# First attention of a two-layer network in fp32: values projected once, head blocks copied, bias and head difference folded into the output weight, buffers doubled

## The chip, the cores and the metric

One NeuronCore of a Trainium2 chip runs the whole program. The metric is the device time of one execution in microseconds (us); several executions are made and their median is given. All arithmetic is fp32.

## What is computed

The network has two layers over 64 sequences of 64 tokens with 256 features. The change touches only the first of the program's eight stages: the conditioning of the input and the first attention, whose result is added to the input.

```python
def _L0_cond_ref(Efou, y, weight):
    ys = y * (1.0 / np.sqrt(np.float32(weight.shape[0])))
    d = jax.lax.rsqrt(jnp.einsum('bi,io->bo', ys * ys, weight * weight) + EPS)
    return jnp.einsum('bsi,io->bso', Efou * ys[:, None, :], weight) * d[:, None, :]

def _L0_attn_ref(x, Wq, bq, Wk, bk, Wv, bv, Wp, bp, lambda_q1, ...):
    q = (x @ Wq.T + bq).reshape(Bb, Nn, H, hd).transpose(0, 2, 1, 3)      # H = 16, hd = 16
    ...                                                                    # k and v alike
    lv = (l1 - l2 + LAMBDA_INIT).mean()                                    # one number from the lambdas
    a1 = softmax(q1 @ k1.T * scale); x1 = a1 @ v1                          # heads 0 to 7
    a2 = softmax(q2 @ k2.T * scale); x2 = a2 @ v2                          # heads 8 to 15
    return jnp.concatenate([x1 - lv * x2, x2], axis=-1) @ Wp.T + bp

x = x + _L0_attn_ref(_L0_cond_ref(x, cond_1024, L0_cond_weight), ...)
x = x + ...                                                                # seven further stages
```

## The kernel before

The program is written engine by engine: in a stage, each engine has its own instruction stream, in the order in which the code emits it, and the streams meet only at semaphores (`Signal`; `done(t, n)` is the n-th signal of a name in turn t, `before(t)` the state ahead of turn t). Stages follow one another behind a barrier. So the order in which the code of one engine stands is the order in which that engine works, and a wait holds all that stands behind it on the same engine.

`stage_attend` (L420) works on tokens in feature-major form (features on partitions). The 4096 tokens are cut into 8 groups of 512 (`GROUPS`, `GT`); a group is 8 sequences, and is worked in 4 tiles of 128 tokens (`TILES`), two sequences each (`BT`). Each engine runs seven groups in a hardware loop and the eighth behind it (`loop`, L452). A group goes like this.

- Modulate: GpSimd scales the group's input by the condition (`scale`, L491), TensorE multiplies by the conditioning weight (`modulate`, L522) into the accumulator banks 6 and 7, VectorE multiplies by the norm into `cT` (`modulated`, L647). `cT` holds every sequence twice side by side, because the value matmul (L541) wants both copies.
- Project: TensorE makes Q and then K (`project`, L530), ScalarE copies them out with their bias (L602).
- Tile by tile: GpSimd builds a block of keys, masked by head (`pool_kblock`, L348, one buffer), TensorE makes the scores of 8 heads at a time for the two halves m = 0, 1 (`pe_scores`, L356), VectorE takes the maximum (L364) and subtracts it (L367) into `p` (one buffer), ScalarE takes the exponential (L372), TensorE transposes the probabilities (`pe_turn`, L380), ScalarE copies them out (`act_turned`, L388), TensorE multiplies them with the values in 16 small matmuls (`pe_heads`, L407; a column of ones beside each head's values gives the sum of the probabilities). VectorE divides by the sums (L654, L656), adds the value bias (L658) and subtracts lv times the second half of the heads from the first (L659). TensorE transposes the finished heads (`back`, L550) and ScalarE copies them to `oT` (L608).
- Values: TensorE makes the values of a tile in four matmuls (L541), one pair for each of the two sequences, from the doubled `cT`, so that every sequence's values stand on both halves of the partitions; VectorE copies them through a mask into `v2` (`dve_values`, L396, one buffer), which leaves zeros where a head pair's other head stands.
- Output: TensorE multiplies `oT` by the output weight (L578) into banks 6 and 7, VectorE adds bias and input (L674).

On TensorE a tile j stands as scores(j), turn(j-1), heads(j-1), values(j), back(j-1). Behind the last tile come the next group's modulate, turn and heads of the last tile between the two projections, back and output. The next group's scores wait for the output's addition, `out`, because both use banks 6 and 7 (L553).

## Time and profile before

| | us |
|---|---|
| median of 3 runs (2897.18 to 2905.53) | 2902.41 |
| profiled execution | 2898.82 |
| span of its profile, first to last instruction | 2897.0 |
| TensorE busy | 2387.0 (82%) |
| VectorE busy | 1525.0 (53%) |
| ScalarE busy | 1120.9 (39%) |
| GpSimd busy | 981.1 (34%) |
| mean granted TensorE clock | 0.921 |

The shares are means over eight stages that have little in common. What a change in the first stage is worth has to be read from the timeline of that stage, and from which wait ends last in it.

### The profile page before, as it was taken

How to read it: one execution, taken by the hardware profiler on the slowest of the kernel's cores; microseconds unless marked ns; L12 is line 12 of the kernel's file. 1: busy time of each engine (PE TensorE's matmuls, PEld its weight loads, DVE VectorE, ACT ScalarE, POOL GpSimd, SP SyncE). 2: the span in 40 equal slices, each digit the busy share in tenths (PEclk: the TensorE clock that was granted, in tenths of full speed). 3: DMA queues.
4: the chain of work that ended last, by engine and by line, in shares of the span. 5: the costliest groups of instructions: out<-in, count | busy, mean ns of one | idle time of the engine just before them, and what ended most of it. 6: DMA issues, size and time to landing. Idle time of an engine off the chain costs nothing. (4 is left out here: it accounts for less than half of the span.)

```text
span 2897.0 us, 38836 instructions
## 1 busy us (share of the span) xinstructions
PE 2387.0 (82%) x12390; PEld 1630.1 (56%) x12390; DVE 1525.0 (53%) x3636; ACT 1120.9 (39%) x2945; POOL 981.1 (34%) x944
## 2 busy tenths in 40 slices
PE   5888887877789649999648887599999998997997
PEld 3445453444457526666425554256565777784876
DVE  3454456566552558888678871665651222233325
ACT  2222224565532115656434433354543333332330
POOL 3342423222225645555335555112110000008244
PEclk9999998888899869999869998799999999988999
DMA  6100000000027820000100000110000100003454
GB/s 222 75 0 0 0 1 0 1 0 0 0 115 248 259 68 1 0 0 0 48 15 15 15 8 2 29 30 15 23 33 0 66 0 0 0 0 113 153 168 149
DMA packets 85593, 135.66 MB, mean 47 GB/s; under 512 B 9186, under 2 KB 71011, under 8 KB 84323
## 3 DMA queue, kind: packets, MB, share of 16 engines
q1 hardware_dynamic: 73186, 100.63, 10.6%
q0 software_dynamic: 12288, 33.57, 3.7%
q8 instruction: 60, 0.98, 0.1%
q14 instruction: 59, 0.48, 0.1%
HBM read 77.41 MB, written 56.75 MB: 46 GB/s over the span
## 5 line engine op out<-in xcount | busy, mean ns | idle before, releaser
L2678 PEld LDWEIGHTS ps<-sb 128*128 128x128 f32 x1536 | 186.4, 191 | 54.6 <-DVE sb L2736 43.4
L348 POOL TENSOR_TENSOR sb<-sb 128x512 f32<-128x512 f32 x128 | 129.4, 1043 | 257.3 <-ACT sb L602 188.3
L2678 PE MATMUL ps<-sb 128*128 128x64 f32 x1536 | 191.8, 275 | 25.9 <-DVE sb L2736 24.1
L2650 POOL COPY sb<-sb 128x512 f32 x16 | 9.8, 611 | 362.6 <-DVE sb L2736 362.6
L1619 POOL TENSOR_TENSOR sb<-sb 128x512 f32<-128x512 f32 x128 | 129.5, 1046 | 6.5 <-ACT sb L1742 6.5
L769 PE MATMUL ps<-sb 128*128 (+1 forms) x192 | 98.7, 676 | 39.1 <-DVE sb L911 26.7
L1989 PE MATMUL ps<-sb 128*128 128x512 f32 x256 | 123.0, 637 | 3.5 <-DVE sb L2161 3.5
L911 DVE TENSOR_TENSOR sb<-ps,sb 128x512 f32<-128x512 f32 x128 | 85.4, 688 | 76.6 <-PE ps L797 52.2
L797 PE MATMUL ps<-sb 64*128 64x256 f32 x512 | 108.8, 461 | 19.0 <-DVE sb L911 18.8
L2662 PE MATMUL ps<-sb 128*128 (+1 forms) x408 | 121.5, 404 | 2.4 <-PEq L2633 2.4
L849 ACT ACTIVATE sb<-sb 128x256 f32<-128x256 f32 x256 | 103.3, 404 | 46.3 <-DVE sb L911 45.4
L2381 PE MATMUL ps<-sb 128*128 128x256 f32 x512 | 113.6, 381 | 6.2 <-ACT sb L2426 6.2
L2376 PE MATMUL ps<-sb 128*128 128x512 f32 x256 | 115.3, 605 | 3.8 <-ACT sb L2421 1.9
L1998 PE MATMUL ps<-sb 128*128 128x256 f32 x512 | 111.9, 379 | 0.8 <-ACT sb L2040 0.8
L2381 PEld LDWEIGHTS ps<-sb 128*128 128x128 f32 x512 | 96.2, 190 | 25.4 <-ACT sb L2426 12.8
L1998 PEld LDWEIGHTS ps<-sb 128*128 128x128 f32 x512 | 97.2, 190 | 17.8 <-issue 3.3
L2277 POOL TENSOR_TENSOR sb<-sb 128x1024 f32<-128x1024 f32 x8 | 18.8, 2350 | 258.1 <-ACT sb L2398 258.1
L2850 POOL DMA_INDIRECT sb<-ys,words x64 | 62.9, 982 | 122.3 <-DMA ys<-sb 56.8
L797 PEld LDWEIGHTS ps<-sb 64*128 64x128 f32 x512 | 78.6, 217 | 40.4 <-DVE sb L911 29.8
L3074 DVE TENSOR_TENSOR sb<-sb 128x512 f32<-128x512 f32 x40 | 32.8, 822 | 122.5 <-ACT sb L3014 122.5
L2728 DVE TENSOR_TENSOR sb<-sb 128x128 f32<-128x128 f32 x64 | 18.7, 293 | 147.9 <-ACT sb L2711 147.9
L1697 PE MATMUL ps<-sb 128*128 128x512 f32 (+1 forms) x256 | 96.1, 522 | 0.0
(422 smaller groups left out, 5872.0 us busy)
## 6 DMA issues: line engine op xcount, KB each, us to landing
sb<-xs SPq DMA_DIRECT2D x80, 256.0 KB, 3.8
ys<-sb SPq DMA_DIRECT2D x80, 256.0 KB, 2.6
xs<-sb SPq DMA_DIRECT2D x20, 512.0 KB, 15.0
sb<-gates SPq DMA_DIRECT2D x32, 256.0 KB, 4.7
sb<-w_exp SPq DMA_DIRECT2D x1, 4616.0 KB, 15.2
sb<-x SPq DMA_DIRECT2D x8, 512.0 KB, 3.9
xr<-sb SPq DMA_DIRECT2D x32, 128.0 KB, 2.9
sb<-xr SPq DMA_DIRECT2D x8, 512.0 KB, 4.4
```

The source lines that it names most:

```text
L348: ins = pool.tensor_tensor(self.kb[:, m, b, :, :], bc(keys(m, b), 1, HH), bc(const(self.core, "head"), 2, NS), ALU.mult)
L769: ins = pe.matmul(core.bank(2 * n + m), w_[:, k, m * P:(m + 1) * P], X[:, k, bass.ds(t * GT, GT)], start=(k == 0), stop=(k == KD - 1))
L797: ins = pe.matmul(core.bank(n)[:, i * D:(i + 1) * D], xeT[RANK * lo:RANK * lo + RANK, r, j * P:(j + 1) * P], VgT[RANK * lo:RANK * lo + RAN ...
L849: ins = act.activation(df[n % 2][:, i, :], df[n % 2][:, i, :], ACT.Square, accum_out=r2[:, j, e:e + 1])
L1619: ins = pool.tensor_tensor(kb[(i - 3) % 2][:, m, b, :, :], bc(qkT[(i - 3) % 2][:, 2 + m, b * NS:(b + 1) * NS], 1, HH), bc(const(core, "hea ...
L1697: ins = pe.matmul(core.bank(bank)[:, 0:hi - lo], uT[(i - 1) % 2][:, k, :], Wqkv[:, k, lo:hi], start=(k == 0), stop=(k == KD - 1))
L1989: ins = pe.matmul(core.bank(4 + m % 4), Wf1[:, k, m * P:(m + 1) * P], uTs[:, k, :], start=(k == 0), stop=(k == KD - 1))
L1998: ins = pe.matmul(core.bank(4 + j)[:, 0:D], f1T[:, m, j * P:(j + 1) * P], Wf2[:, m, :], start=(m == 0), stop=(m == KF - 1))
L2376: ins = pe.matmul(core.bank(4 + m % 4), W1[:, k, m * P:(m + 1) * P], uT1[:, k, :], start=(k == 0), stop=(k == KD - 1))
L2381: ins = pe.matmul(core.bank(4 + j)[:, 0:D], gT[:, m, j * P:(j + 1) * P], W2[:, m, :], start=(m == 0), stop=(m == KF - 1))
L2662: yield lambda n=n, m=m, k=k, dst=dst: pe.matmul(dst, W[n][:, k, m * P:(m + 1) * P], x(k), start=(m == 0 and k == 0), stop=False, skip_gro ...
L2678: ins = pe.matmul(gate(i, n)[:, m, :], W[n][:, KD + k, m * P:(m + 1) * P], x[:, k, :], start=False, stop=(k == KD - 1), skip_group_check=True)
```

## The change

All of it lies in `stage_attend` and in `Attention`, which only this stage uses.

- `cT` holds each sequence once. The values of a tile are two matmuls for both sequences (L541 before), 256 columns, with each sequence on its own half of the partitions.
- ScalarE (`act_low`) and VectorE (`dve_high`) copy head blocks of 64 partitions from there to `v2`: two each per tile, one that stays on its partitions and one that goes to the other half. The rest of `v2` is set to zero once at the start, on GpSimd. `dve_values` and its mask are gone.
- The value bias is no longer added to the heads (it passes through the softmax average unchanged): once, at the start, the output weight times that bias is added to the output bias. The difference of the heads is folded once into the output weight's second half (`folded`). So L658 and L659 are gone.
- Key block, `p` and `v2` have two buffers each.
- K is projected before Q, GpSimd's key block waits for K alone, and the output projection goes to banks 5 and 4, so that the next group's first scores don't wait for `out`; the second tile's do.
- On TensorE a tile stands in a new order: scores(j), back(j-2), turn(j-1), values(j), heads(j-1).
- The bias row's own load is gone (the bias comes with the weights), and the stage has 34 signals instead of 30.

```diff
     def pool_kblock(self, pool, t, j, keys):
-        pool.wait_ge(*self.g["scores"].done(t, 2 * j))
+        self.free(pool, "scores", t, j, 2)
...
-    def dve_values(self, dve, t, j, bank):
...
+    def free(self, eng, sig, t, j, per):
+        eng.wait_ge(*(self.g[sig].done(t, per * (j - 1)) if j >= 2 else self.g[sig].before(t)))
...
+    def block(self, j, bank, b, a):
+        half = slice(NS * a, NS * a + NS)
+        src = self.core.bank(bank)[NS * b:NS * b + NS, 0:D].rearrange("p (h a d) -> p h a d", h=HEADS // 2, a=2)
+        return self.v2[j % 2][b][half, :, a, 0:HD], src[:, :, a, :]
+
+    def act_low(self, act, t, j, bank):
+        self.free(act, "heads", t, j, 1)
+        for a in range(2):
+            ins = act.activation(*self.block(j, bank, 0, a), ACT.Copy)
+        self.g["low"].mark(ins, t)
+
+    def dve_high(self, dve, t, j, bank):
+        self.free(dve, "heads", t, j, 1)
+        for a in range(2):
+            ins = dve.tensor_copy(*self.block(j, bank, 1, a))
+        self.g["high"].mark(ins, t)
...
     def pe_heads(self, pe, t, j):
         pe.wait_ge(*self.g["probs_t"].done(t, 2 * j + 2))
-        pe.wait_ge(*self.g["values"].done(t, j + 1))
+        pe.wait_ge(*self.g["high"].done(t, j + 1))
+        pe.wait_ge(*self.g["low"].done(t, j + 1))
...
                 def main(t, nxt):
-                    pool.wait_ge(*g["qk"].done(t, 2 * KD))
+                    pool.wait_ge(*g["qk"].done(t, KD))
...
                     def values(j):
                         if j:
-                            pe.wait_ge(*g["values"].done(t, j))
-                        for b in range(BT):
-                            s = BT * j + b
-                            for k in range(KD):
-                                ins = pe.matmul(core.bank(2)[:, b * D:(b + 1) * D], cT[:, k, s].rearrange("p a s -> p (a s)"), Wv[:, k, :],
+                            pe.wait_ge(*g["high"].done(t, j))
+                            pe.wait_ge(*g["low"].done(t, j))
+                        for k in range(KD):
+                            ins = pe.matmul(core.bank(VALUES)[:, 0:D], cT[:, k, j * P:(j + 1) * P], Wv[:, k, :], start=(k == 0), stop=(k == KD - 1))
...
-                    pe.wait_ge(*g["out"].before(t))
                     pe.wait_ge(*g["qk"].done(t, 2 * KD))
                     for j in range(TILES):
                         att.pe_scores(pe, t, j, lambda m, b: qT[:, m, (BT * j + b) * NS:(BT * j + b + 1) * NS])
-                        if j:
+                        if j == 0:
+                            values(0)
+                            pe.wait_ge(*g["out"].before(t))
+                        else:
+                            if j >= 2:
+                                back(j - 2)
                             att.pe_turn(pe, t, j - 1)
+                            values(j)
                             att.pe_heads(pe, t, j - 1)
-                        values(j)
-                        if j:
-                            back(j - 1)
                     last = TILES - 1
+                    back(last - 1)
                     if nxt is not None:
                         pe.wait_ge(*g["shifted"].done(t, 2 * TILES))
-                        modulate(nxt, 6)
+                        modulate(nxt)
                     att.pe_turn(pe, t, last)
                     if nxt is not None:
...
-                        project(nxt, 0)
+                        project(nxt, Wk, K)
                     att.pe_heads(pe, t, last)
                     if nxt is not None:
-                        project(nxt, 1)
+                        project(nxt, Wq, Q)
+                        pe.wait_ge(*g["qk"].done(nxt, KD))
                     back(last)
...
+                pe.wait_ge(*g["folded"].done(0, 1))
+                for m in range(KD):
+                    for k in range(KD):
+                        ins = pe.matmul(core.bank(BACK)[:, m:m + 1], Wp[:, k, m * P:(m + 1) * P], bv[:, k:k + 1], start=(m == 0 and k == 0),
...
                     for j in range(TILES):
                         if j == 0:
                             low(0)
                         if j >= 2:
                             back_t(j - 2)
                         if j:
                             att.act_turned(act, t, j - 1)
                         att.act_exp(act, t, j)
                         if j:
                             low(j)
...
-                        g["link"](dve, dve.tensor_tensor(o, o, bv, ALU.add), t)
-                        g["head_out"].mark(dve.scalar_tensor_tensor(o[:, 0:P], o[:, P:D], neglv, o[:, 0:P], ALU.mult, ALU.add), t)
...
                 modulated(0)
+                g["folded"].mark(dve.scalar_tensor_tensor(Wp[:, 1, :], Wp[:, 0, :], neglv, Wp[:, 1, :], ALU.mult, ALU.add), 0)
+                dve.wait_ge(*g["pbias"].done(0, 1))
+                g["bias"](dve, dve.tensor_tensor(bp, core.bank(BACK)[:, 0:KD], bp, ALU.add), 0)
```

Three places show what the new order is. The names are the code's lines; `ps` is the accumulator memory and `sb` the working memory, then partitions by elements of the output and a count. First, TensorE in a middle tile. Before (L356 scores, L380 turn, L407 heads, L541 values, L550 back):

```order
L356 MATMUL ps<-sb 64x512 x2
L354 REGISTER_ALU
L356 MATMUL ps<-sb 64x512 x2
L380 MATMUL ps<-sb 128x128 x8
L407 MATMUL ps<-sb 64x34 x16
L541 MATMUL ps<-sb 128x256 x4
L550 MATMUL ps<-sb 128x128 x2
```

And TensorE in the same tile after (L357 scores, L557 back, L380 turn, L549 values, L417 heads):

```order
L357 MATMUL ps<-sb 64x512 x2
L355 REGISTER_ALU
L357 MATMUL ps<-sb 64x512 x2
L557 MATMUL ps<-sb 128x128 x2
L380 MATMUL ps<-sb 128x128 x8
L549 MATMUL ps<-sb 128x256 x2
L417 MATMUL ps<-sb 64x34 x16
```

The back transpose moved from the tile's end to behind the scores (and belongs to an older tile), the values from behind the heads to ahead of them, and two of the four value matmuls are gone.

Second, VectorE behind the subtraction L367 of a middle tile, before (L654 to L659 finish the heads, L396 copies the values):

```order
L654 RECIPROCAL sb<-ps 128x16
L166 REGISTER_ALU
L656 TENSOR_TENSOR sb<-ps,sb 128x256
L658 TENSOR_TENSOR sb<-sb 128x256
L166 REGISTER_ALU
L659 SCALAR_TENSOR_TENSOR sb<-sb 128x128
L669 REGISTER_ALU
L396 TENSOR_TENSOR sb<-ps,sb 128x16x16 x2
```

And after (L405 is `dve_high`, L680 and L682 divide the heads):

```order
L686 REGISTER_ALU
L405 COPY sb<-ps 64x8x16 x2
L680 RECIPROCAL sb<-ps 128x16
L165 REGISTER_ALU
L682 TENSOR_TENSOR sb<-ps,sb 128x256
```

The copies of the values moved ahead of the division, became half as tall, and two operations are gone.

Third, ScalarE from one tile's exponentials to the next tile's copies of the turned probabilities, before (L372 exponential, L608 copy of the transposed heads, L388 copies of the turned probabilities):

```order
L372 ACTIVATE sb<-sb 128x512
L606 REGISTER_ALU
L607 ISA
L608 ACTIVATE sb<-ps 128x2x128
L388 ACTIVATE sb<-ps 128x512 x2
```

And after (L399 is `act_low`, L627 the copy of the transposed heads):

```order
L372 ACTIVATE sb<-sb 128x512
L630 REGISTER_ALU
L399 ACTIVATE sb<-ps 64x8x16 x2
L626 ISA
L627 ACTIVATE sb<-ps 128x2x128
L388 ACTIVATE sb<-ps 128x512 x2
```

Two small copies came in between the exponentials and the copy of the heads.

## Rows read from the trace of the kernel before

**Rows 1.** Busy time by engine in one group (window, length, engines, clock, DMA, GB/s).

```profile
core 0: us, PE busy (x) PEld busy (x) DVE busy (x) ACT busy (x) POOL busy (x), PEclk, DMA share, GB/s
93.80:144.20 50.40, 42.14 (x264) 24.77 (x264) 24.82 (x44) 13.22 (x24) 18.36 (x18) 1.00 0.00 0
```

**Rows 2.** Timeline of a middle tile (start, length, engine, line, operation, [idle <-releaser]).

```profile
108.80 1.94 PE L356 MATMUL ps<-sb 128*64 128x512 f32 x8
110.67 1.09 PE L380 MATMUL ps<-sb 128*128 128x128 f32 x8
112.50 1.85 PE L407 MATMUL ps<-sb 128*64 128x34 f32 x32 [0.74 <-ACT sb L388]
114.28 1.99 PE L541 MATMUL ps<-sb 128*128 128x256 f32 x8
...
114.75 0.42 DVE L656 TENSOR_TENSOR sb<-ps,sb 128x256 f32<-128x256 f32 x1
...
116.11 0.40 PE L550 MATMUL ps<-sb 128*128 128x128 f32 x2
...
116.44 1.94 PE L356 MATMUL ps<-sb 128*64 128x512 f32 x8
```

**Rows 3.** Timeline of the first tile of the same group.

```profile
93.78 1.94 PE L356 MATMUL ps<-sb 128*64 128x512 f32 x8 [1.23 <-DVE sb L674]
...
95.81 4.04 POOL L348 TENSOR_TENSOR sb<-sb 128x512 f32<-128x512 f32 x4 [3.06 <-PE ps L356]
...
97.27 0.69 DVE L367 TENSOR_TENSOR sb<-ps,sb 128x512 f32<-128x512 f32 x1
...
99.98 1.94 PE L356 MATMUL ps<-sb 128*64 128x512 f32 x8 [2.33 <-POOL sb L348]
```

**Rows 4.** Timeline of the border ahead of that group, from modulate on.

```profile
73.58 3.62 PE L522 MATMUL ps<-sb 128*128 128x512 f32 x8
...
77.35 1.23 DVE L647 TENSOR_TENSOR sb<-ps,sb 128x1024 f32<-128x1024 f32 x1 [0.47 <-PE ps L522]
...
78.72 3.67 PE L530 MATMUL ps<-sb 128*128 128x512 f32 x8 [0.65 <-DVE sb L647]
...
82.33 1.85 PE L407 MATMUL ps<-sb 128*64 128x34 f32 x32
...
84.10 3.70 PE L530 MATMUL ps<-sb 128*128 128x512 f32 x8
...
87.64 0.38 PE L550 MATMUL ps<-sb 128*128 128x128 f32 x2
...
88.86 3.70 PE L578 MATMUL ps<-sb 128*128 128x512 f32 x8 [0.83 <-ACT sb L608]
...
92.71 0.75 DVE L674 SCALAR_TENSOR_TENSOR sb<-ps,sb 128x512 f32 x1 [0.96 <-PE ps L578]
```

**Rows 5.** Timeline of the stage's start, up to the first scores.

```profile
33.16 0.69 ACT L602 ACTIVATE sb<-ps,sb 128x512 f32<-128x512 f32 x1 [1.03 <-PE ps L530]
...
36.60 0.69 ACT L602 ACTIVATE sb<-ps,sb 128x512 f32<-128x512 f32 x1 [1.03 <-PE ps L530]
...
41.63 3.68 PE L356 MATMUL ps<-sb 128*64 128x512 f32 x8 [5.07 <-POOL sb L348]
```

**Rows 6.** Timeline of the last group: its first scores and the stage's last output.

```profile
399.20 1.94 PE L356 MATMUL ps<-sb 128*64 128x512 f32 x8 [0.95 <-DVE sb L674]
...
441.40 0.75 DVE L674 SCALAR_TENSOR_TENSOR sb<-ps,sb 128x512 f32<-128x512 f32 x1 [1.39 <-PE ps L578]
```

**Rows 7.** ScalarE's copy of the transposed heads, all of them (busy, mean ns, idle).

```profile
L608 ACT ACTIVATE sb<-ps 128x256 f32<-128x256 f32 x32 | 12.2, 382 | 66.4 <-PE ps L550 66.4
```

**Rows 8.** Busy time and clock in three stretches, columns as in the first group.

```profile
41.60:49.60 8.00, 6.68 (x18) 3.04 (x18) 3.52 (x6) 1.26 (x2) 4.04 (x4) 0.64 0.38 100
...
194.60:246.60 52.00, 43.80 (x264) 25.04 (x265) 24.77 (x44) 13.22 (x24) 18.36 (x18) 0.97 0.00 0
...
2580.00:2600.00 20.00, 20.00 (x125) 20.00 (x125) 6.27 (x22) 4.82 (x9) 0.00 (x0) 0.67 0.00 1
```

More of the change, by code:

```diff
@@ L425, in stage_attend @@
         bias = lambda i: core.at(W_ATTEND + 2560 + KD * i, KD)
-        bq, bk, bp = (bias(i) for i in range(3))
+        bq, bk, bp, bv = (bias(i) for i in range(4))
         X = core.at(R1, KD, T)
@@ L444, in stage_attend @@
         w2 = core.at(work + 6 * K1 + 128, KD, D)
-        att = Attention(core, g, R3, scores=(6, 7), turned=(0, 1), heads=3)
+        att = Attention(core, g, R3, work + 2 * K1, scores=(6, 7), turned=(0, 1), heads=3)
         tiny = core.at(work + 7 * K1, 64)
@@ L521, in modulate, with project @@
                         for k in range(KD):
[L522 removed]
+                            ins = pe.matmul(core.bank(6 + m), Wc[:, k, m * P:(m + 1) * P], xs[:, k, :], start=(k == 0), stop=(k == KD - 1))
                         ins.then_inc(g["modulated"].sem, 1)
[L525 removed]
+                def project(t, W, banks):
                     pe.wait_ge(*g["cond"].done(t, KD))
@@ L529, in project @@
                         for k in range(KD):
-                            ins = pe.matmul(core.bank(((2, 5), (0, 1))[n][m]), (Wq, Wk)[n][:, k, m * P:(m + 1) * P], cT[:, k, :, 0, :],
-                                            start=(k == 0), stop=(k == KD - 1))
+                            ins = pe.matmul(core.bank(banks[m]), W[:, k, m * P:(m + 1) * P], cT[:, k, :], start=(k == 0), stop=(k == KD - 1))
                         ins.then_inc(g["qkv"].sem, 1)
@@ L597, in _, with project @@
                 g["lam_exp"].mark(act.activation(tiny[:, 32:48], tiny[:, 0:16], ACT.Exp), 0)
-                def project(t, n):
-                    for m in range(KD):
-                        act.wait_ge(*g["qkv"].done(t, KD * n + m + 1))
-                        g["qk"].mark(act.activation((qT, kT)[n][:, m, :], core.bank(((2, 5), (0, 1))[n][m]), ACT.Identity, bias=(bq, bk)[n][:, m:m + 1]), t)
+                def project(t):
+                    for n, (dst, b, banks) in enumerate(((kT, bk, K), (qT, bq, Q))):
+                        for m in range(KD):
+                            act.wait_ge(*g["qkv"].done(t, KD * n + m + 1))
+                            g["qk"].mark(act.activation(dst[:, m, :], core.bank(banks[m]), ACT.Identity, bias=b[:, m:m + 1]), t)
                 def main(t, nxt):
@@ L640, in _ @@
                 dve.wait_ge(*g["droot"].done(0, 1))
-                g["pre_act"].mark(dve.reciprocal(dT, dT), t)
-                dve.wait_ge(*g["pre_act"].done(0, 1))
+                g["pre_act"](dve, dve.reciprocal(dT, dT), t)
                 def modulated(t):
```

142 lines of the change are left out of this document (70 added, 72 removed).

## Prediction, written before the changed kernel was run

> **What bounds the kernel now.** I first cut the span into stages, because the change touches only the first of eight. The stage's last output is written at 441.40 + 0.75 = 442.15 us [rows 6], and the next stage starts its matmuls only after that, so a microsecond saved in the stage is a microsecond of the kernel. The stage repeats eight equal groups. An undisturbed one lasts 50.4 us, with TensorE busy for 42.1 of them, VectorE 24.8, GpSimd 18.4 and ScalarE 13.2, at a granted clock of 1.00 [rows 1]. No engine is full, so I read the timeline of one group for the loop that closes on itself.
>
> In a middle tile (scores start to scores start, 116.44 - 108.80 = 7.64 us [rows 2]) TensorE goes scores 1.87, transposes of the probabilities and the wait for ScalarE's copies of them 1.83 (110.67 to 112.50), head outputs 1.78, values 1.83, then the transpose of the finished heads at 116.11, and the next scores 0.33 later. That transpose waits for VectorE's four operations on the head outputs: it comes 3.61 us after the head matmuls start. The value matmuls lie inside those 3.61 us. So what closes the loop is 1.87 + 1.83 + 3.61 + 0.33 = 7.64, and the values are hidden.
>
> The first tile of a group has another limit: its second scores start 2.33 us late, released by GpSimd's block of keys, which could begin only at 95.81, when the first scores had been read out of the same buffer, and takes 4.04 [rows 3]. Then comes the border between groups: from the modulate matmuls (73.58) through both projections, the last heads and the output projection to the next scores (93.78) it is 20.2 us [rows 3, 4].
>
> **The change part by part.**
>
> Values once. Half of the value matmuls go: about 0.9 us per tile of TensorE time. Alone that is worth nothing in a middle tile, since they lay under VectorE's wait. The same holds for the second buffer of key blocks: GpSimd's 4.04 us fit into 7.64 anyway. Both become useful through the new order.
>
> New order on TensorE. In tile j the transpose of the finished heads now belongs to tile j-2 and stands behind the scores; the values stand between the transposes of the probabilities and the heads. A middle tile is then: scores 1.87; back transposes 0.37 (0.33 here, plus a little for a switch); transposes, values, heads' wait: ScalarE's copies allow the heads 1.83 after the transposes start, and the two matmul pieces need about 0.9 for the transposes, half of 1.83 for the values, and up to 0.2 for going over to the narrow form (the way from K projection to heads is 3.61 [rows 4] where the one from Q projection to a transpose is 87.64 - 84.10 = 3.54), so 1.83 to 2.0, and I take 1.90; heads 1.78. Sum 5.92 against 7.64: 1.72 less. What must hide: VectorE's tile (two maxima and two subtractions at about 0.7 [rows 3], the copies at most 0.76 by ScalarE's price below, reciprocal 0.3 and product 0.42) is some 4.3 us of work and 4.6 to 5.0 with gaps; GpSimd's 4.04; ScalarE's two copies, two exponentials, back copy and the two new small copies about 3.5. All are below 5.92, and by the places of the waits the back transpose has about 1 us to spare on VectorE, the values' copies 2 to 3 us.
>
> Head copies. Each of four copies moves 64 partitions by 128 elements. No row shows that form. ScalarE's nearest is 128 partitions by 256 elements out of the accumulator memory at 0.382 us [rows 7]. I take 0.28 (half of the elements, some fixed part), bound it by 0.1 and 0.38, and none of it is on the path while the covers above hold.
>
> Bias and head difference. VectorE loses two operations per tile. From head matmuls to the product ready is now 114.75 + 0.42 + 0.05 - 112.50 = 2.72 instead of 3.61 [rows 2]; that counts only at the last two tiles of a group. Once at the start, VectorE folds the weights and TensorE does four one-column matmuls for the bias: at most 2 us, under the wait for the first key block, where TensorE sits idle for 5.07 us today [rows 5].
>
> First tile. The first two key blocks are made ahead, since the K projection now comes before Q and there are two buffers. The second scores then wait for VectorE's subtractions of the first: the second half can start 97.27 + 0.69 - 93.78 = 4.2 after the first scores started [rows 3], its half takes 0.94, so the transposes start at 5.15 and the third scores at 5.15 + 1.90 + 1.78 = 8.83. Today they start at 108.80 - 93.78 = 15.02. GpSimd's third block starts about 2.03 after the first scores (as in 95.81 - 93.78) and the fourth is done by about 12.2 (two blocks of 4.04 and the next group's scaling, two operations of the four that make a block, between); the scores that need it come at 14.75.
>
> The border. Scores of tile 3 at 8.83 + 5.92 = 14.75. Its heads (of tile 2) at + 1.87 + 0.37 + 1.90 = 18.89; the back transposes now stand alone before the modulate matmuls and wait the full 2.72, so modulate starts at 21.98 (today 50.4 - 20.2 = 30.2). Modulate to K projection is 78.72 - 73.58 = 5.14; VectorE's product there has half the elements (0.69 instead of 1.23), so 4.60, and the projection starts at 26.58. Then, as today, 3.61 + 1.77 + 3.54 + 1.22 up to the output projection and 3.5 for it [rows 4]: 13.64. Today the next scores wait 1.4 more for the output to be added, since they share its banks; now they do not. Next scores at 40.2: 10.2 us less per group. The key block is not late there: K's second copy (0.69 [rows 5]) ends some 4.4 after the projection's start, GpSimd's first block some 4.3 after that, 5 us before the scores.
>
> Start. Today the key blocks wait for the last of four projection copies (36.60 + 0.69 = 37.29), and the first scores come 41.63 - 37.29 = 4.34 later. With K first they wait for the second copy, which starts at 33.16 now and, behind the shorter product (1.23 - 0.69 = 0.54), at 32.62: 32.62 + 0.69 + 4.34 = 37.65, so first scores at 37.7 instead of 41.63 [rows 5]. One small load less and four more semaphores to clear ahead of the loads lie within 0.6 either way, by estimate; I take zero.
>
> End. First scores of the last group to its last output is 442.15 - 399.20 = 42.95 [rows 6]. Without projections: transposes of tile 3 at 21.98, heads 23.88, back 26.60, output projection at most 1.22 later, its second half read 92.71 - 88.86 = 3.85 after its start plus 0.75: 32.4. That is 10.5 less.
>
> Clock. Seven groups from 41.63 to 399.20 take 357.6, against 7 x 50.4 = 352.8: 4.8 us go to stretches at the lower of the two clock levels (2.4 and 1.2 GHz). The first shows it: granted clock 0.64 from 41.6 to 49.6 [rows 8], after 5.07 idle; others come at second scores behind the 2.33 wait. In the new order no wait of TensorE within a tile is over 1 us, so I expect most of this back, and leave 2 us of it lost (between 0 and 7).
>
> **Sum.** Start 3.9 + seven groups 7 x 10.2 = 71.4 + lost clock 4.8 + end 10.5 = 90.6, less 2 = 88.6 us. The profiled execution has a span of 2897.0 and a time of 2898.8, so 2810 for it; that run lies 3.6 below the median of 2902.4, which becomes 2813.
>
> A rule that speaks against the change: the granted clock was only 0.67 in a stretch in which TensorE was busy all 20 of 20 us [rows 8], so a busy engine alone does not hold it. The Trainium skill, "TensorE: Matmul & The Clock Gate", Part 1, says that the default is the throttled state and that activity releases it. The change takes away wide value matmuls and leaves narrow heads. By that rule the clock might fall in middle tiles; for the present tile, with longer waits, no row shows that (1.00 [rows 1]). By the rows the time is 2813; by the rule it would be one of those of the second or third rival.
>
> **The rivals.**
>
> First: VectorE becomes the tile's bound. It does subtractions, copies and products strictly in order, and the back transpose waits for its product. For it: its tile would be 4.6 to 5.0 against 5.92, so 0.1 us more at each of some nine operations would suffice. Against it: none of today's gaps behind an operation are that long. Price: up to 1.7 in three tiles of eight groups, 41 us; the first tile and border gains stay. Time 2823 to 2855.
>
> Second: the clock falls now and then in the middle tiles. A fall costs 1.6 us (a group with one lasts 52.0 [rows 8] instead of 50.4). Once per group: 13 us, 2826. Once per tile: 32 x 1.6 = 51, 2864.
>
> Third, slower than before: the clock stays at the lower level through whole groups, as in the 20 us stretch. TensorE then is the path: some 37 of 40.2 us per group are its work, and at a mean clock c they take 37/c. The gain of 10.2 is gone at 1/c - 1 = 0.28, c = 0.78; at 0.70 a group is 40.2 + 15.9 = 56.1, and the kernel some 2940. Against it: the same kinds of matmul hold 1.00 now with more waiting.
>
> Fourth: the change doesn't do what it says, the tile keeps its 7.64 because values and heads wait for the new small copies behind the exponentials on ScalarE. Those copies would have to be over 2 us each against 0.38; I give it nothing of its own and count it with the first.
>
> **How the numbers follow.** Forecast (2803 to 2823) 0.75; first rival 0.14; second 0.06; third 0.02; more gain than 2803 0.03. The low end is the clock loss at 0 and middle tiles at 5.6. To hold 8 in 10 the range takes in the forecast and the cheaper third of the first and second rivals: 2803 to 2832. Faster by over 0.3% (about what a measurement of this kernel can tell from no change) in all cases but the third: 0.97; slower 0.02; same 0.01.
>
> **What would show it.** First output of the next stage's matmuls near 352 us; 40 us between the first scores of successive groups; about 5.9 between scores in the middle; no TensorE wait on GpSimd behind the first group; scores of a new group not released by the output's addition; clock near 1.00. If middle tiles are 6.5 or more with TensorE waiting for VectorE, the first rival holds; if slots of single matmuls lengthen, the second or third.

## The result, and the profile of the changed kernel

The changed kernel takes 2804.61 us (median of four runs, 2802.66 to 2807.65) against 2899.8 for the kernel before in the same comparison, a ratio of 0.9673 (95% interval 0.9661 to 0.9685): 95 us, or 3.3%, faster. It was forecast at 2813, with a range from 2803 to 2832.

The profiled execution of the changed kernel has a time of 2805.3 and a span of 2803.5. Two windows of it, one group (from first scores to first scores) and the whole stage; the columns are window, length, busy time of each engine with its number of instructions, granted clock, busy share of the DMA engines, GB/s:

```profile
core 0: us, PE busy (x) PEld busy (x) DVE busy (x) ACT busy (x) POOL busy (x), PEclk, DMA share, GB/s
77.46:117.16 39.70, 37.72 (x249) 21.94 (x248) 19.03 (x36) 14.71 (x32) 18.09 (x18) 1.00 0.19 78
...
0.00:346.60 346.60, 306.92 (x2000) 179.24 (x2000) 155.72 (x300) 123.04 (x263) 148.03 (x155) 1.00 0.17 62
```

A group lasts 39.70 us instead of 50.4 [rows 1]. TensorE's busy time fell only from 42.1 to 37.7, VectorE's from 24.8 to 19.0; so 4.4 us of the 10.7 saved are work that TensorE no longer does, and 6.3 are waits that are gone. TensorE is now busy for 95% of the group. Its clock was 1.00 over the whole stage.

A middle tile, TensorE's timeline of the changed kernel (start, length, engine, line, operation, idle before it and what released it):

```profile
86.28 1.91 PE L357 MATMUL ps<-sb 128*64 128x512 f32 x7
88.13 0.44 PE L557 MATMUL ps<-sb 128*128 128x128 f32 x2
88.40 1.04 PE L380 MATMUL ps<-sb 128*128 128x128 f32 x8
89.27 1.03 PE L549 MATMUL ps<-sb 128*128 128x256 f32 x4
90.23 1.67 PE L417 MATMUL ps<-sb 128*64 128x34 f32 x29
...
91.91 1.48 PE L357 MATMUL ps<-sb 128*64 128x512 f32 x5
```

No row shows an idle time: from 86.28 to 91.91, in 5.63 us instead of 7.64 [rows 2], scores, the transpose of the finished heads (L557), the transposes of the probabilities, the values (L549) and the heads follow each other without a wait. VectorE is the one that now waits, in the same tile, for the heads:

```profile
92.12 0.26 DVE L680 RECIPROCAL sb<-ps 128x16 f32<-128x16 f32 x1 [1.00 <-PE ps L417]
92.41 0.42 DVE L682 TENSOR_TENSOR sb<-ps,sb 128x256 f32<-128x256 f32 x1
...
93.75 0.44 PE L557 MATMUL ps<-sb 128*128 128x128 f32 x2
```

The last row is TensorE's transpose of these heads, which starts 0.92 us after the product's end. The first tile and the border in the same view, and behind them the stage's last output projection (342.12) and last output:

```profile
77.46 1.94 PE L357 MATMUL ps<-sb 128*64 128x512 f32 x8
...
81.69 1.08 PE L357 MATMUL ps<-sb 128*64 128x512 f32 x4 [0.23 <-DVE sb L367]
...
98.52 0.44 PE L557 MATMUL ps<-sb 128*128 128x128 f32 x2 [0.81 <-DVE sb L682]
98.79 3.62 PE L532 MATMUL ps<-sb 128*128 128x512 f32 x8
...
103.40 3.67 PE L540 MATMUL ps<-sb 128*128 128x512 f32 x8
...
113.53 3.70 PE L590 MATMUL ps<-sb 128*128 128x512 f32 x8 [0.83 <-ACT sb L627]
117.16 1.08 PE L357 MATMUL ps<-sb 128*64 128x512 f32 x4
...
342.12 3.70 PE L590 MATMUL ps<-sb 128*128 128x512 f32 x8 [0.47 <-ACT sb L627]
...
345.86 0.75 DVE L696 SCALAR_TENSOR_TENSOR sb<-ps,sb 128x512 f32<-128x512 f32 x1 [0.96 <-PE ps L590]
```

The second scores no longer wait for GpSimd (2.33 before [rows 3]) but 0.23 for VectorE's subtraction. The next group's scores stand right behind the output projection, where they had waited for the output's addition. Two longer waits are left in a group, 0.81 and 0.83, and both lie in the border. The stage's last output is the addition at 345.86 + 0.75 = 346.61, against 442.15 [rows 6]: 95.5 us earlier. The span shrank by 93.5, because the later stages, whose code is the same, took 2.0 longer in this execution.

### The profile page after: what moved, and what is told of

It is laid out like the page before. It is cut to its first block and busy times, and to the rows that moved or that the text cites. A ratio compares the mean times of both kernels' runs of the same rounds, so it can differ in the third digit from the quotient of the medians.

```text
span 2803.5 us, 38637 instructions
## 1 busy us (share of the span) xinstructions
PE 2351.3 (84%) x12270; PEld 1612.4 (58%) x12270; DVE 1479.2 (53%) x3574; ACT 1133.2 (40%) x3009; POOL 980.6 (35%) x947
## 5 line engine op out<-in xcount | busy, mean ns | idle before, releaser
L2704 PEld LDWEIGHTS ps<-sb 128*128 128x128 f32 x1536 | 186.4, 191 | 54.6 <-DVE sb L2762 43.4
L2407 PEld LDWEIGHTS ps<-sb 128*128 128x128 f32 x512 | 96.2, 190 | 25.4 <-ACT sb L2452 12.8
L2024 PEld LDWEIGHTS ps<-sb 128*128 128x128 f32 x512 | 97.2, 190 | 17.8 <-issue 3.3
L795 PEld LDWEIGHTS ps<-sb 128*128 128x128 f32 x192 | 42.2, 224 | 94.1 <-issue 94.1
```

Of the source, the lines that this page charges most:

```text
L795: ins = pe.matmul(core.bank(2 * n + m), w_[:, k, m * P:(m + 1) * P], X[:, k, bass.ds(t * GT, GT)], start=(k == 0), stop=(k == KD - 1))
L2024: ins = pe.matmul(core.bank(4 + j)[:, 0:D], f1T[:, m, j * P:(j + 1) * P], Wf2[:, m, :], start=(m == 0), stop=(m == KF - 1))
L2407: ins = pe.matmul(core.bank(4 + j)[:, 0:D], gT[:, m, j * P:(j + 1) * P], W2[:, m, :], start=(m == 0), stop=(m == KF - 1))
L2704: ins = pe.matmul(gate(i, n)[:, m, :], W[n][:, KD + k, m * P:(m + 1) * P], x[:, k, :], start=False, stop=(k == KD - 1), skip_group_check=True)
```

## The experiments

Two questions were open behind the result: what carries the gain, and how near the rivals had been. Three runs cut work out of the kernel before, five undo or move one thing in the kernel after, two load its VectorE, and the last two follow what its rows point to. Each time is a median, with the kernel before measured beside it at 2897.12 (first four), 2900.05 (next four) and 2902.63 (last four). The kernel after was not measured again beside them, so a difference to its 2804.61 is one between comparisons whose kernel before lay up to 2.8 us from 2899.8, and is good to about 3 us.

The five parts that were undone one at a time cost 19, 45, 9, 11 and 15 us, some 100 together and so more than the whole gain: they depend on each other and can't be read as shares of it. The halved values, the copies of head blocks and the folded bias were not put back into the kernel after; what each of these is worth there is not shown.

**Bias and head difference left out of the kernel before.** Two of VectorE's four operations on the heads (L658, L659) go without a substitute, so those terms are missing from the result.

```diff
-dve.tensor_tensor(o, o, bv, ALU.add)
-dve.scalar_tensor_tensor(o[:, 0:P], o[:, P:D], neglv, o[:, 0:P], ALU.mult, ALU.add)
```

> The kernel before without the two VectorE operations per tile that add the value bias and subtract the second half of the heads (both are left out of the result here). Theory (two equal covers): in a middle tile the transpose of the heads waits for the longer of two things, VectorE's chain (ready 3.5 to 3.6 us after the head matmuls start) and TensorE's own value matmuls (1.78 + 1.83 = 3.61). Taking away one of them alone gives almost nothing: at most 0.1 us in two tiles of a group, 1.0 in the one tile where VectorE runs slower beside GpSimd's scaling, 0.9 once at the end. About 10 us in all, so 2890 against 2900. Rival (less work counts as such): 0.8 us of VectorE in each of 32 tiles, 26 us, 2874.

Measured 2889.83, ratio 0.9979 (0.9968 to 0.9989): 7 us. In TensorE's timeline of a middle tile the values now close the loop:

```profile
106.53 1.94 PE L356 MATMUL ps<-sb 128*64 128x512 f32 x8
...
112.00 1.99 PE L541 MATMUL ps<-sb 128*128 128x256 f32 x8
113.84 0.38 PE L550 MATMUL ps<-sb 128*128 128x128 f32 x2
114.15 1.08 PE L356 MATMUL ps<-sb 128*64 128x512 f32 x4
```

Its scores start at 106.53 and 114.15, 7.62 apart: as long as before, although VectorE has two operations less and the transpose at 113.84 waits for none of them. What was gained lies in the tile ahead of it, the group's second, which takes 7.77 (scores at 98.76) where it took 8.82 (99.98 to 108.80 [rows 2, 3]).

**Half of the value matmuls left out of the kernel before.** One of the two contraction steps of L541 goes, so the values miss half of their sum.

```diff
-for k in range(KD):
-    ins = pe.matmul(..., Wv[:, k, :], start=(k == 0), stop=(k == KD - 1))
+k = 0
+ins = pe.matmul(..., Wv[:, k, :], start=True, stop=True)
```

> The kernel before with half of its value matmuls (the second half of the contraction is left out of the values, everything else stays). Theory (two equal covers): VectorE's chain of 3.5 to 3.6 us behind the head matmuls stands, so the 0.9 us that TensorE saves per tile turn into waiting: 0 to 2 us in all, 2898 to 2900. Rival (less work): 0.9 us in each of 32 tiles, 29 us, 2871.

Measured 2906.92, ratio 1.0032 (1.002 to 1.0043): slower, by 10 us, where neither theory had a loss. TensorE has less to do and waits longer, and the clock falls behind that. The second scores of a group and the back transpose in its timeline, and two stretches of one group each, from about one output projection to the next, in the view by windows (columns as above):

```profile
101.22 3.63 PE L356 MATMUL ps<-sb 128*64 128x512 f32 x8 [3.19 <-POOL sb L348]
...
111.37 0.56 PE L550 MATMUL ps<-sb 128*128 128x128 f32 x2 [1.69 <-DVE sb L659]
```

```profile
89.95:143.68 53.73, 42.44 (x248) 22.29 (x248) 24.61 (x44) 13.21 (x25) 18.35 (x19) 0.94 0.00 0
143.68:195.23 51.55, 40.74 (x248) 22.49 (x248) 24.28 (x44) 13.32 (x25) 18.17 (x19) 0.97 0.00 0
```

The wait ahead of the second scores grew from 2.33 to 3.19, which is the 0.86 saved ahead of it (values 1.99 to 1.13), and the scores then took 3.63 instead of 1.94, at a granted clock of 0.53 (101.2 to 104.8). The five groups read in this view have a clock of 0.94 or 0.97 and last 51.6 to 53.7; with the sixth the mean is 52.4, against 357.6 / 7 = 51.1 in the kernel before. From first scores to first scores all seven groups have a clock below 1.00, where three of seven had in the kernel before. The profiled execution, 2916.17, was the slowest of the seven, 9 us above their median, so it shows the loss larger than the median has it.

**Both cuts in the kernel before.** The result misses what the last two missed.

```diff
-dve.tensor_tensor(o, o, bv, ALU.add)
-dve.scalar_tensor_tensor(o[:, 0:P], o[:, P:D], neglv, o[:, 0:P], ALU.mult, ALU.add)
 ...
-for k in range(KD):
+k = 0
```

> Both cuts of the two runs before in the kernel before (bias, head difference and half of the value contraction are left out of the result), order and buffers as before. Theory (two equal covers): now both covers shrink, from 3.61 to 2.7 us, so two middle tiles gain 0.9 and the tile beside the scaling 1.9: 3.7 us per group, 30 us in all, 2870. That is three times the sum of the two single runs. Rival (the two add up): the sum of the two single gains, some 10 us, 2890; or by work alone 55 us, 2845.

Measured 2879.97, ratio 0.9943 (0.9927 to 0.996): 17 us. One after the other the cuts gave 7 and minus 10, together they give 17; so in a middle tile the two had covered each other. Rows of TensorE's timeline:

```profile
98.15 3.42 PE L356 MATMUL ps<-sb 128*64 128x512 f32 x8 [3.20 <-POOL sb L348]
...
106.73 1.94 PE L356 MATMUL ps<-sb 128*64 128x512 f32 x8
...
113.66 1.94 PE L356 MATMUL ps<-sb 128*64 128x512 f32 x8
```

The tile falls from 7.64 to 113.66 - 106.73 = 6.93. That is 10 us short of the 2870 expected, and the first row shows a part of the reason: the wait for GpSimd's single buffer is still 3.20, and scores behind it run at the lower clock level (3.42 instead of 1.94). With less work alone, and the waits left in, some of the gain goes back to the clock.

**Back transpose at the end of its tile again, in the kernel after.**

```diff
-if j >= 2:
-    back(j - 2)
 att.pe_turn(pe, t, j - 1)
 values(j)
 att.pe_heads(pe, t, j - 1)
+back(j - 1)
```

> The changed kernel with the transpose of the finished heads put back to the end of its own tile (ScalarE's copy of it moves along); everything else of the change stays. Theory (the order is what pays): TensorE again waits 2.65 us from the head matmuls to VectorE's product, so a middle tile goes from 5.63 to about 6.7; two such tiles per group, less 0.3 at the group's end: 1.8 us per group, 15 us in all, 2819 to 2820 against 2805. Rival (the gain of the middle tile comes from the work taken out, the order is worth nothing): 2805.

Measured 2823.74, ratio 0.9743 (0.9727 to 0.9759), 19 us above the kernel after, where 15 were expected. TensorE's timeline of a middle tile:

```profile
131.39 1.94 PE L357 MATMUL ps<-sb 128*64 128x512 f32 x8
...
137.80 0.44 PE L557 MATMUL ps<-sb 128*128 128x128 f32 x2 [0.81 <-DVE sb L678]
138.17 1.94 PE L357 MATMUL ps<-sb 128*64 128x512 f32 x8
```

A tile is 6.78, 1.15 more: the wait of 0.81 that stands once per group in the kernel after now stands in each tile, and the other 0.34 lie in the steps beside it. The clock stays at 1.00 in all seven groups, and a group lasts 42.0, 2.3 more.

**One buffer of key blocks in the kernel after.**

```diff
-self.free(pool, "scores", t, j, 2)
+pool.wait_ge(*self.g["scores"].done(t, 2 * j))
-self.kb[j % 2]
+self.kb[0]
```

> The kernel after, with one buffer of key blocks instead of two; everything else stays. GpSimd may then start a tile's two multiplications only when the scores of the tile before are done, and takes 2.03 us for each. Theory (the second buffer is needed because GpSimd's two multiplications lie beside a whole tile): in a group's first tile the second scores move from 4.23 to about 7 us after the first, and a middle tile becomes 2.03 + 2.03 + 2.03 of GpSimd and scores plus a handover, 6.2 instead of 5.63. That is some 2.8 + 2 x 0.57 = 3.9 us in each of eight groups, 31 us, about 2836, and the clock that TensorE is granted falls again in some tiles, because it waits there, which would add to it. Rival (with the shorter TensorE sequence the key blocks are covered anyway): 2805, the time of the kernel after.

Measured 2850.11, ratio 0.9819 (0.9797 to 0.984): 45 us above the kernel after. GpSimd and TensorE take turns, in the timeline and then in two groups by windows:

```profile
134.57 1.94 PE L357 MATMUL ps<-sb 128*64 128x512 f32 x8 [3.20 <-POOL sb L349]
...
136.60 4.04 POOL L349 TENSOR_TENSOR sb<-sb 128x512 f32<-128x512 f32 x4 [2.15 <-PE ps L357]
...
140.77 1.94 PE L357 MATMUL ps<-sb 128*64 128x512 f32 x8 [0.58 <-POOL sb L349]
```

```profile
128.37:172.25 43.88, 37.96 (x250) 21.73 (x249) 19.02 (x36) 14.63 (x32) 18.17 (x18) 1.00 0.00 0
172.25:218.16 45.91, 40.58 (x249) 23.20 (x248) 19.02 (x36) 14.69 (x32) 18.17 (x18) 0.93 0.00 0
```

The tile of 6.20 is there as forecast, and a group at full clock is 43.88, 4.18 longer than 39.70 (3.9 expected). Eight times 4.18 are 33. Most of the other 12 lies in the six other groups that are followed by one, which last 0.8 to 2.0 longer than 43.88, 8.5 in all; the one in the second row shows the clock at 0.93.

**Q projected ahead of K in the kernel after.** GpSimd's first block then waits for both.

```diff
-project(nxt, Wk, K)
+project(nxt, Wq, Q)
 att.pe_heads(pe, t, last)
-project(nxt, Wq, Q)
+project(nxt, Wk, K)
```

> The kernel after, with the query projection put ahead of the key projection again, as in the kernel before; GpSimd's first multiplication then waits for both. Theory (what stands between the key projection and the next group's first scores is a chain through GpSimd, which the query projection covers only when it is behind): the first scores of each group come later by about the time of a projection less what the query's projection cost at the end, 1.5 us in each of seven groups, and the first group starts some 4 us later: about 2820. Rival (the next group's order is set by TensorE, so the order of two projections doesn't matter): 2805.

Measured 2814.05, ratio 0.9701 (0.968 to 0.9722): 9 us above the kernel after. The first scores of a group in TensorE's timeline:

```profile
123.55 0.65 PE L357 MATMUL ps<-sb 128*64 128x512 f32 x2 [0.32 <-POOL sb L349]
```

The first scores wait 0.32 for GpSimd, the third scores come 9.45 after the first instead of 8.82, and a group lasts 40.72, 1.02 more rather than 1.5. The start is 3.35 later (first scores at 40.48 instead of 37.13). By these the stage should lose 7 x 1.02 + 3.35 = 10.5; it lost 15.2, with a clock of 0.93 in the first group, which lasts 42.35 instead of 40.33, and a last output projection of 6.45 us instead of 3.70, and the later stages of that execution gave 5 back. So the order of the projections has its price where it was expected, at the start, at the border and in the first tile, of some 10 us instead of 15.

**The first scores behind the output's addition, in the kernel after.**

```diff
+pe.wait_ge(*g["out"].before(t))          # ahead of scores(0)
 ...
 values(0)
-pe.wait_ge(*g["out"].before(t))
```

> The kernel after, but the first scores of a group wait for the output of the group before to have left TensorE's accumulation banks, as in the kernel before. Theory: at the border the first scores are then behind that eviction, some 1 to 1.2 us, in seven groups: about 2812. Rival (the eviction is over by the time the new key block is there): 2805.

Measured 2815.94, ratio 0.9703 (0.9683 to 0.9723): 11 us above the kernel after. The wait, and the stage's last output projection, in TensorE's timeline:

```profile
119.46 1.94 PE L357 MATMUL ps<-sb 128*64 128x512 f32 x8 [1.22 <-DVE sb L696]
...
350.80 6.53 PE L590 MATMUL ps<-sb 128*128 128x512 f32 x8 [0.47 <-ACT sb L627]
```

A group lasts 40.98, 1.28 more, and the seventh 1.01 more: 8.7 in all. The rest is the stage's last output projection, 6.53 instead of 3.70, which ran at the lower clock although the waits ahead of it are those of the kernel after; it is not put down to this wait. So the output's own banks take a wait off the border that was really on the path.

**One buffer for the probabilities and one for the value blocks, in the kernel after.**

```diff
-self.p[j % 2][:, m, :]
+self.p[0][:, m, :]
 ...
-self.v2[j % 2][b][half, :, a, 0:HD]
+self.v2[0][b][half, :, a, 0:HD]
```

> The kernel after, with one buffer for the probabilities and one for the value blocks instead of two each; the key blocks keep two. Theory (in a middle tile VectorE is idle for 0.17 + 1.00 us, and TensorE never waits, so the later start of the subtraction and of the value copies is taken up by that): 0 to 4 us, 2805 to 2809. Rival (the two extra buffers carry the gain, because VectorE has no room left): a middle tile becomes as long as before's handover, about 1.1 us more in three tiles of eight groups, 26 us, 2831.

Measured 2819.79, ratio 0.9711 (0.9689 to 0.9732): 15 us above the kernel after, between the two theories. The timeline of VectorE and TensorE in a group, and two groups by windows:

```profile
94.58 0.60 DVE L405 COPY sb<-ps 64x128 f32<-64x128 f32 x2 [0.85 <-PE ps L417]
...
95.50 0.42 DVE L682 TENSOR_TENSOR sb<-ps,sb 128x256 f32<-128x256 f32 x1
...
96.14 0.44 PE L557 MATMUL ps<-sb 128*128 128x128 f32 x2
...
101.61 0.44 PE L557 MATMUL ps<-sb 128*128 128x128 f32 x2 [1.51 <-DVE sb L682]
```

```profile
79.85:120.25 40.40, 37.72 (x250) 21.95 (x249) 18.84 (x36) 15.29 (x32) 18.10 (x18) 1.00 0.11 46
120.25:162.31 42.06, 39.39 (x249) 22.59 (x248) 18.84 (x36) 15.29 (x32) 18.11 (x18) 0.96 0.00 0
```

The copies of the values now stand behind the heads on VectorE, so the product comes later. In a middle tile that costs nothing, as the theory had it: back transposes at 90.52 and 96.14, 5.62 apart. But in the last tile, where the back transpose stands alone, the wait is 1.51 instead of 0.81 (1.54 in the eighth group), in all eight groups, and in three of seven groups the clock fell behind it (0.96; the modulate matmuls at 142.36 take 5.20 instead of 3.62). 8 x 0.70 + 3 x 1.66 = 10.6, and a last output projection of 6.26 instead of 3.70, 2.6: 13 of the 15.9 by which the stage is longer; the last group's heads, 3.23 instead of 1.85, are another 1.4. What the theory had missed was the last tile.

**Three and seven more reciprocals on VectorE per tile, in the kernel after.**

```diff
+for i in range(3):       # the second run: range(7)
+    dve.reciprocal(core.at(CONSTQ + 288 + HEADS * i, HEADS), att.out()[:, :, HD])
 dve.reciprocal(rs, att.out()[:, :, HD])
```

> The kernel after, with three more reciprocals of 128x16 on VectorE in each tile, written to a spare place and used by nobody, before the real one: some 3 x 0.29 = 0.87 us of VectorE per tile on the way from the heads to the product. Theory (in a middle tile VectorE is idle for 0.17 + 1.00 = 1.17 us, so it has more room than the prediction's rival gave it): middle tiles stay at 5.63, but the last tile's product, for which TensorE waits 0.81 us in each group and another 0.81 at the end, comes 0.87 later, 8 x 0.87 + 0.87 = about 8 us, and up to 1.7 us for each group in which the clock then falls: 2812 to 2824. Rival (VectorE is as good as full, as the prediction's first rival has it, and nine added tenths are paid in every tile): 32 x 0.87 - some 3 = 25 us, 2830.

> As the run with three more reciprocals, with seven: some 2.0 us of VectorE per tile. Theory: that is 0.85 more than the 1.17 us of idle time, so that now VectorE sets the middle tiles, 5.63 + 0.85 = 6.5, three handovers in each group; with 2.0 at each last tile's product and once more at the end: 8 x (3 x 0.85 + 2.0) + 2 = 38 us, 2843, and more if the clock falls because TensorE waits in each tile. Rival (VectorE isn't a bound even then, since its chain has buffers on both sides): only the last tile's 2.0, 18 us, 2823.

Measured 2813.28, ratio 0.9696 (0.9681 to 0.9711), and 2819.52, ratio 0.9717 (0.9702 to 0.9732): 9 and 15 us above the kernel after. With seven, on VectorE and TensorE:

```profile
94.48 0.93 DVE L681 RECIPROCAL sb<-ps 128x16 f32<-128x16 f32 x7 [0.48 <-PE ps L417]
...
95.56 0.42 DVE L684 TENSOR_TENSOR sb<-ps,sb 128x256 f32<-128x256 f32 x1
...
96.12 0.44 PE L557 MATMUL ps<-sb 128*128 128x128 f32 x2
...
101.67 0.44 PE L557 MATMUL ps<-sb 128*128 128x128 f32 x2 [1.59 <-DVE sb L684]
```

The load was smaller than I meant. 0.29 is what a reciprocal takes when the product behind it needs its result (92.12 to 92.41 in the kernel after); independent ones start 0.12 apart (95.33 is the start of the real one, behind seven from 94.48), so the product came 0.34 and 0.78 later, not 0.87 and 2.0. So the second run doesn't reach the point where VectorE becomes the bound, and the rivals of these two expectations stay undecided as written. Middle tiles are still 5.62 (back transposes at 90.50 and 96.12), but with little left: between the end of the product and the back transpose stand 96.12 - 95.56 - 0.42 = 0.14 us, where the kernel after has 93.75 - 92.41 - 0.42 = 0.92, and where TensorE does wait for the product it starts 0.06 behind its end (98.52 - 98.04 - 0.42). The room for VectorE in a middle tile is thus 0.92 - 0.06 = 0.86 us, not the 1.17 of its idle time, and seven reciprocals left 0.08 of it.

**Modulate ahead of the back transpose of the last tile but one.** The two waits of the border are what the rows of the kernel after still show.

```diff
-back(last - 1)
 if nxt is not None:
     pe.wait_ge(*g["shifted"].done(t, 2 * TILES))
     modulate(nxt)
+back(last - 1)
```

> The kernel after, with the next group's modulation ahead of the transpose of the last tile but one, for which TensorE waits 0.81 us in every group; the modulation needs nothing of that tile. Theory: TensorE sets the border, so the wait goes from each of seven groups: 7 x 0.81 = 6 us, up to 8 since the key projection also comes earlier, 2797 to 2799. Rival (the border is set by GpSimd's chain or by VectorE, which then scales the modulated input behind the same product as before): 2805.

Measured 2796.45, ratio 0.9642 (0.9629 to 0.9655): 8 us faster than the kernel after. A group lasts 38.62, which is 1.08 less: the wait of 0.81, and the transpose's own 0.27, most of which now stands where TensorE would wait for VectorE's product on the modulated input (from modulate to the K projection it is 4.69 with the transpose in it and 4.61 without).

**And the query projection split around the last back transpose.** ScalarE copies that transpose ahead of the second half.

```diff
-project(nxt, Wq, Q)
+project(nxt, Wq, Q, [0])
 ...
 back(last)
+project(nxt, Wq, Q, [1])
```

> As the run before, and the two halves of the next group's query projection on either side of the last tile's transpose, with ScalarE copying that transpose ahead of the second half: the second half then covers the 0.83 us for which the output projection waits for the copy. Theory (TensorE's own work and its waits are the whole of the border): another 7 x 0.83 = 6 us, about 2792. Rival (another engine sets the border once the first wait is gone): the time of the run before, 2798.

Measured 2790.66, ratio 0.9617 (0.9604 to 0.963): the fastest, 14 us below the kernel after, with an interval that doesn't meet that kernel's. TensorE's timeline of the border, and a group by windows:

```profile
95.52 3.70 PE L532 MATMUL ps<-sb 128*128 128x512 f32 x8
99.06 0.38 PE L557 MATMUL ps<-sb 128*128 128x128 f32 x2
...
105.58 1.98 PE L540 MATMUL ps<-sb 128*128 128x512 f32 x4
107.41 0.38 PE L557 MATMUL ps<-sb 128*128 128x128 f32 x2
107.62 1.88 PE L540 MATMUL ps<-sb 128*128 128x512 f32 x4
109.34 3.60 PE L592 MATMUL ps<-sb 128*128 128x512 f32 x8
```

```profile
112.90:150.40 37.50, 37.29 (x251) 21.92 (x250) 19.03 (x36) 14.71 (x32) 18.09 (x18) 1.00 0.00 0
```

No wait is left in a border, and TensorE is busy for 37.29 of 37.50 us. By that, what is left to gain in a group is TensorE's own work; no run tried it.

## Why the prediction came out as it did

Sign, size and mechanism were right; the time lies in the range, but near its low end (2803; one of the four runs took 2802.66), and the median came 8 us below the forecast. Of these, 2.6 are the kernel before's own median, 2899.8 in this comparison instead of 2902.4; the saving itself is 95 us where the sum has 88.6. (2902.4 - 88.6 is 2813.8; the prediction wrote 2813.) The sum, step by step, for the profiled execution:

| step | forecast | measured |
|---|---|---|
| start: first scores earlier | 3.9 | 41.63 - 37.13 = 4.5 |
| seven groups, with the clock (71.4 + 4.8 - 2) | 74.2 | 357.6 - 278.5 = 79.1 |
| end: last group's first scores to last output | 10.5 | 42.95 - 30.97 = 12.0 |
| stage | 88.6 | 95.5 |
| later stages | 0 | -2.0 in the span |

The 278.5 are 315.64 - 37.13, the first scores of the eighth and of the first group. The 4.9 by which the seven groups did better are 7 x 0.5 for the shorter group, 2.0 for clock that was not lost, less 0.6 in the first group (40.33), whose second scores wait 0.99 for GpSimd.

*The start* was 0.5 earlier than forecast: the projections began at 28.35 instead of 29.43, where the sum had only the 0.54 of the shorter product. The modulate matmuls ahead of them began 0.22 earlier, which is all that the load and the semaphores, taken as zero, can have given, and took 5.83 instead of 6.16.

*The bound of the old tile.* Confirmed as two covers of nearly equal length. With VectorE's operations alone removed the tile stayed at 7.62, and with half of the values alone removed nothing was gained; both together took 0.7 off it. "Alone that is worth nothing in a middle tile" was right for the tile and too kind for the kernel, which lost 10 us, a case that had no place in the prediction.

*The new middle tile*, 5.92 forecast and 5.63 measured. The order of the waits was right; three terms were too large. From the transposes of the probabilities to the heads I took 1.90 and it is 1.83 (90.23 - 88.40), and from heads to scores it is 1.68 (91.91 - 90.23), not the 1.78 that the way from heads to values had; for the back transpose I added "a little for a switch" to 0.33, and it is 0.27. The low end of the range, with "middle tiles at 5.6", covered that.

*First tile*: second half of the second scores 4.2 behind the first scores forecast, 4.23 measured; third scores 8.83 forecast, 8.82 measured. GpSimd released no scores behind the first group. With a single key buffer the same tile paid 3.20, so this buffer carries more than any other single part that was undone (45 us).

*The border*: modulate at 21.98 forecast, 21.33 measured (0.3 from the shorter middle tile, the rest from the same shorter terms in the last tile); to the K projection 4.60 against 4.61; from there to the next scores 13.64 against 13.76. The scores were not released by the output's addition, and undoing that cost 1.28 a group where the prediction had 1.4.

*The clock* kept 1.00 in every group, so the 2 us left as lost were not lost. The second rival's price was right (1.5 to 1.7 for a fall, 1.6 forecast), and its event did happen, in neighbours of this kernel and in the border instead of the middle tiles: with one wait of 1.51 there instead of 0.81. The third, a clock that stays low through whole groups, showed in no run: the lowest mean of a group is 0.91, in the kernel before with both cuts. The default state that the Trainium skill names ("TensorE: Matmul & The Clock Gate", Part 1), throttled until activity releases it, did not come back in the kernel after with its narrow heads: the trace has 1.00.

*The first rival*, VectorE as the bound, had its price "0.1 us more at each of some nine operations", 0.9 a tile. The runs with single buffers for probabilities and values (0.16 left by the same reckoning: 96.14 - 95.50 - 0.42 - 0.06) and with seven reciprocals (0.08 left) used most of a room of 0.86 and kept the tile at 5.62. So the room was judged rightly, and the rival failed since VectorE's operations stayed at the lengths taken from the rows. What VectorE costs beyond that point was not tried.

*The end* was 1.4 shorter than forecast: the last back transpose comes at 341.21 - 315.64 = 25.57 instead of 26.60, and the output projection 342.12 - 341.21 = 0.91 behind it where the prediction took its upper bound, 1.22. One term of it was met by luck: the sum has the last output projection at full clock, and in this execution it took 3.70 (5.40 in the kernel before), but in eight of the nine runs that vary this kernel it took 4.94 to 6.53, in five of them behind the same waits (0.81, 0.74, 0.81 and 0.47). A fall there would have taken back 1.2 to 2.8 us.

## What to carry to other kernels

Where two engines cover each other's work for about the same time, shortening one of them yields nothing, and a change has to be counted as a whole, along the loop that closes; the order in which the bounding engine's stream takes up its waits is then worth as much as the work removed. Count the engine's own busy time in a group against the group's length: here 37.7 of 39.7 said that 2.0 us were left, and two moves of whole steps into the two remaining waits took 2.2 (the busy time itself came down to 37.3). Waits that stand beside other work cost nothing in a middle tile, but the last tile of a loop has no such cover, and it should be costed on its own.

## What the runs showed of the hardware

Taking matmuls away from a kernel made it slower. With half of the value matmuls gone and every wait left in place (2906.92 against 2897.12), TensorE's wait ahead of a group's second scores rose from 2.33 to 3.19 us and the scores behind it took 3.63 instead of 1.94, the lower of the two clock levels, in a stretch of one group with a granted clock of 0.94.

How often the clock fell went with the length of one wait. In the border of each group TensorE waits once for VectorE's product. Behind a wait of 0.81 (the kernel after) none of seven groups had a fall, behind 1.15 (three more reciprocals) one had, behind 1.51 (single buffers) and 1.59 (seven more) three of seven each, at otherwise the same order of work; each fall made its group 1.5 to 1.7 us longer. That is seven groups of one execution for each length, and an association: a group with the same wait and no fall stands beside each that fell, and a wait of 1.22 at another place, ahead of the first scores, came with no fall in six groups. Nor does a wait of 0.81 keep the clock: at the stage's end the last output projection, behind waits of 0.81, 0.74, 0.81 and 0.47 within some 6 us, took 3.70 in the kernel after and in one run that varies it, and 4.94 to 6.53 in five others with the same waits. What else decides was not found out.

A 128x16 reciprocal on VectorE costs 0.29 us on a chain and 0.12 in a row of independent ones. The new copies of 64 partitions by 128 elements, whose price the prediction had to bound by 0.1 and 0.38, took 0.29 on VectorE and 0.27 on ScalarE.
